# An edge's attention weights kept in its gathered row, one weighted sum of two 261-column products a step, and ScalarE's weighting placed first

## The chip, the core and the metric

The kernel runs on one core of a Trainium2 chip. A core has TensorE (matrix products, PE in the profile, its weight loads PEld), VectorE (DVE), ScalarE (ACT), GpSimd (POOL) and SyncE (SP, which only starts transfers), each with its own instruction stream; they meet through semaphores. The metric is device time in microseconds of one execution, the median of several.

## What is computed

Four layers run over 3125 nodes of width 512 and 53125 directed edges. The change lies in the first, a graph attention with 8 heads of 64:

```
K = (x @ Wk + bk).reshape(-1, H, DK)
Q = (x @ Wq + bq).reshape(-1, H, DK)
V = (x @ Wv + bv).reshape(-1, H, DV)
senders, receivers = (edge_index[0], edge_index[1])
att = jnp.einsum('mhd,mhd->mh', Q[receivers], K[senders]) / np.sqrt(DK).astype(np.float32)
att = jnp.exp(att + 3.0 - att.max())
ssum = jax.ops.segment_sum(att, receivers, num_segments=N)
denom = ssum[receivers]
att = jnp.where(denom == 0, 0.0, att / jnp.where(denom == 0, 1.0, denom))
msg = att[..., None] * V[senders]
agg = jax.ops.segment_sum(msg, receivers, num_segments=N)
return agg.reshape(-1, H * DV) @ Wff + bff
```

After it come a small feed-forward network on nibbles, a three-layer graph convolution, for which the number of edges of each node is needed too, and a gated feed-forward layer.

## The kernel before, in words

The phases run one after the other. `place_edges` and `project` sort the edges by receiver tile (25 tiles of 125 nodes), compute Q (kept on chip) and K and V, and write K and V of each node side by side into a DRAM table `kv_d` of 1024 floats a row. `adjacency` prepares the later convolution. `attention` is the loop in question, and `after_attention` divides by the weights' sums.

`attention` goes over 232 **steps** of 256 edge slots, in two halves of 128 (one edge a partition); all edges of a step have receivers in one tile. Four steps make a **macro**, which shares one running maximum for the exponential. Each engine runs the same eight-step loop body, written as `slot(i, u)`, in which the stages of different steps stand one behind the other, so that slot u works on step u+2 at one end and on step u-5 at the other. "Slot 0" to "slot 3" below are the slots by u modulo 4.

- GpSimd gathers the K and V rows of step u by index into `kv` (8 steps deep), once the sum of step u-8 has been made.
- ScalarE makes the one-hot matrices of receivers (`distances`, `hots`), copies the turned one-hots from PSUM (`turn_onehots`), and in `weigh` multiplies the V rows of the second half of step u-5 by their weights, one head at a time: eight instructions. In slot 1 it also computes the shift and the weights of the macro that begins at step u-5 (`weights`), and in each slot it notes the shift (`note_shift`), for which it reads the step's tile number into a register.
- TensorE, in its slot: turns the one-hots of step u+1 (`transposes`), multiplies out each edge's Q row (`expand`, the "Q product", after a register load of the tile number), and sums step u-5 (`total`): one-hot times weighted V, 512 columns, into `psA`, and one-hot times weights, 9 columns (8 heads and a column of ones that counts edges), into `psE`. Each of these fp32 products shows as two records in the trace, so the two halves make four. In slot 0 it turns the lanes' maximum (`turn_top`), and in slot 1 it begins with `spread_top`, a tiny product that spreads the running maximum (the "spread").
- VectorE: multiplies Q by K (`multiply`), adds up each head (`reduce`, into the small tile `e`), in slot 3 takes the lanes' maximum (`lane_top`), in slot 0 the running one, weighs the first half of step u-4 (`weigh`) and adds the sums of step u-5 to the tile's accumulator `acc` (`add`), where the first step of a macro first scales what was there by `alpha`.

`psA` had two buffers, `psE` one:

```
pe.wait_ge(msg_ready, i + u + 1)
if not isinstance(i, int) or i + u >= 2:
    pe.wait_ge(added, i + u - 1)
```

and only ahead of the 9-column products `pe.wait_ge(added, i + u)`.

Of the kernel before, what the change touches and what calls it, by code (L numbers as in the profile page):

```python
# [45 lines left out]
U = 8  # L46
# [4 lines left out]
AW = D + H + 1  # L51
# [90 lines left out]
def build(nc, x, src, dst, Wk, bk, Wq, bq, Wv, bv, Wff, bff, Wa, ba, Ws, bs,  # L142
# [3 lines left out]
    kv_d = dram("kv_d", [N, 2 * D])  # L146
# [272 lines left out]
def project(nc, sb_in, ident, eps, x, xq, Wq, bq, Wk, bk, Wv, bv, kv_d, pos, edge_src, edge_dst,  # L419
# [3 lines left out]
    with phase(nc) as sem, ExitStack() as ph:  # L423
# [12 lines left out]
        kv = sb("kv", [P, 2, 2, D])  # L436
# [20 lines left out]
        def _(sp):  # L457
# [18 lines left out]
        @block.gpsimd  # L476
        def _(pool):
            nc.gpsimd.iota(chunk_i[:], [[1, SC]], base=0, channel_multiplier=0).then_inc(chunks_ready, 1)

        @block.vector  # L480
        def _(dve):
# [43 lines left out]
            def add_bias(i, n):  # L525
# [4 lines left out]
                to = xq[0:T, i * D:(i + 1) * D] if n == 0 else kv[0:T, s, n - 1]  # L530
# [373 lines left out]
def macro(i, u):  # L904

    return i // MAC + u // MAC


def attention(nc, sb_in, ident, iota_t, slot_src, slot_dst, step_tile, q, acc, rescale, kv_d, landed):
# [5 lines left out]
    with phase(nc, landed, 32 * NS // U) as sem, ExitStack() as ph:  # L915
        sb = sb_in(ph)
        index = sb("t_index", [P, 2, 2 * MAC], U32)
        kv = sb("t_kv", [P, U, 2, 2 * D])
# [3 lines left out]
        e = sb("t_e", [P, U * 2, H + 1])  # L922
# [9 lines left out]
        psA = ph.enter_context(nc.psum_tensor("t_psA", [P, 2, D], F32))  # L932
# [3 lines left out]
         here_ready, run_ready, spread, shift_ready, w_ready, msg_ready, summed, added, cleared, noted, half_ready, final_ready) = (  # L936
# [3 lines left out]
                                    "half_ready", "final_ready"))  # L940
# [3 lines left out]
        def _(pool):  # L944
            def gather(i, u):
# [18 lines left out]
        def _(act):  # L964
# [16 lines left out]
            def weights(i, u):  # L981
# [4 lines left out]
                w = e[:, 2 * MAC * b:2 * MAC * (b + 1), 0:H]  # L986
# [4 lines left out]
            def weigh(i, u):  # L991
# [3 lines left out]
                for h in range(H):  # L995
                    rows = kv[:, u % U, 1, D + h * DH:D + (h + 1) * DH]
                    t = nc.scalar.mul(rows, rows, e[:, k, h:h + 1])  # L997
# [9 lines left out]
            def slot(i, u):  # L1007
                if u % MAC == 1 and live(i, u - MAC - 1):
                    weights(i, u - MAC - 1)
                if u % MAC == 0 and live(i, u + MAC):  # L1010
# [9 lines left out]
                if live(i, u - 5):  # L1020
                    weigh(i, u - 5)
# [14 lines left out]
        def _(pe):  # L1036
# [66 lines left out]
        def _(dve):  # L1103
            v = nc.vector

            def multiply(i, u):
                dve.wait_ge(landed[u % U], i * (32 // U) + u // U * 32 + 32)
                dve.wait_ge(q_ready, i + u + 1)
                rows = kv[:, u % U, :, 0:D]
                v.tensor_tensor(rows, psQ[:, u % 2], rows, ALU.mult).then_inc(prod, 1)  # L1110

            def reduce(i, u):
                dve.wait_ge(prod, i + u + 1)
                if not isinstance(i, int) or i + u >= U:
                    dve.wait_ge(summed, i + u - U + 1)
                k = 2 * (u % U)
                v.tensor_reduce(e[:, k:k + 2, 0:H], kv[:, u % U, :, 0:D].rearrange("p c (h d) -> p c h d", h=H),  # L1117
                                AX.X, ALU.add).then_inc(reduced, 1)

            def lane_top(i, u):  # L1120
                b = u // MAC % 2
                w = e[:, 2 * MAC * b:2 * MAC * (b + 1), 0:H]
# [1244 lines left out]
```

## Time and profile before

| | |
|---|---|
| median of 3 runs | 4558.7 us (4549.05 to 4573.35) |
| profiled execution | 4568.06 us, span on the core 4566.3 us |
| busy in the span | PE 3765.1, DVE 2543.5, ACT 1386.2, POOL 547.4 us |
| attention phase, first to last instruction | 1085.98 to 2254.41 us |
| mean granted TensorE clock | 0.945 |

An engine's busy time does not say that it sets the pace: that is read from the loop itself, by which wait ends last. Times in the trace are microseconds from the start of the span.

### The profile page before, as it was taken

How to read it: one execution, taken by the hardware profiler on the slowest of the kernel's cores; microseconds unless marked ns; L12 is line 12 of the kernel's file. 1: busy time of each engine (PE TensorE's matmuls, PEld its weight loads, DVE VectorE, ACT ScalarE, POOL GpSimd, SP SyncE). 2: the span in 40 equal slices, each digit the busy share in tenths (PEclk: the TensorE clock that was granted, in tenths of full speed). 3: DMA queues.
4: the chain of work that ended last, by engine and by line, in shares of the span. 5: the costliest groups of instructions: out<-in, count | busy, mean ns of one | idle time of the engine just before them, and what ended most of it. 6: DMA issues, size and time to landing. Idle time of an engine off the chain costs nothing. (4 is left out here: it accounts for less than half of the span.)

```text
span 4566.3 us, 62899 instructions
## 1 busy us (share of the span) xinstructions
PE 3765.1 (82%) x16697; PEld 2589.7 (57%) x16698; DVE 2543.5 (56%) x5771; ACT 1386.2 (30%) x4318; POOL 547.4 (12%) x541
## 2 busy tenths in 40 slices
PE   0188886677999999999767928998998999599999
PEld 0155554333444444444442216897897789498988
DVE  9787776887888778788693042343333221422221
ACT  0000001554767666677512311111111000312211
POOL 0000000002444344444231000000000000000000
PEclk9999998998999999999888959999999999799999
DMA  3110000235666666666410045567557554310100
GB/s 126 42 68 25 26 28 19 112 154 196 216 212 212 208 211 212 208 216 214 128 42 9 0 157 173 162 199 252 166 163 259 169 149 124 113 41 22 38 26 22
DMA packets 252779, 584.31 MB, mean 128 GB/s; under 512 B 24840, under 2 KB 120200, under 8 KB 251109
## 3 DMA queue, kind: packets, MB, share of 16 engines
q1 hardware_dynamic: 185829, 339.25, 22.9%
q0 software_dynamic: 66816, 243.30, 16.7%
q8 instruction: 80, 1.31, 0.1%
q14 instruction: 54, 0.44, 0.0%
HBM read 468.90 MB, written 113.56 MB: 128 GB/s over the span
## 5 line engine op out<-in xcount | busy, mean ns | idle before, releaser
L1862 PE MATMUL psA<-adj,x_hi 125*128 125x500 f32 (+1 forms) x2100 | 775.5, 369 | 132.5 <-DMA adj<-adj_d 131.6
L1862 PE MATMUL psA<-adj,x_lo 125*128 125x500 f32 (+1 forms) x2100 | 772.6, 368 | 0.0
L954 POOL DMA_INDIRECT t_kv<-kv_d,t_index x464 | 465.5, 1003 | 1003.7 <-PE t_psE L1082 585.6
L1862 PEld LDWEIGHTS psA<-adj,x_hi 125*128 125x128 f32 x2100 | 399.1, 190 | 183.6 <-DMA adj<-adj_d 134.5
L1075 PE MATMUL t_psA<-t_kv,t_oh 128*125 128x512 f32 x928 | 483.1, 623 | 12.8 <-issue 1.6
L1051 PE MATMUL t_psQ<-q,t_ohT 125*128 x928 | 462.2, 622 | 30.8 <-issue 29.9
L997 ACT ACTIVATE t_kv<-t_kv,t_e 128x64 f32<-128x64 f32 x1856 | 465.4, 336 | 0.0
L1862 PEld LDWEIGHTS psA<-adj,x_lo 125*128 125x128 f32 x2100 | 399.2, 190 | 46.2
L1956 DVE TENSOR_TENSOR z_lo<-psA,z_hi 128x500 fp32r<-128x500 f32 (+1 forms) x84 | 46.5, 615 | 601.8 <-ACT z_hi L1910 601.8
L1110 DVE TENSOR_TENSOR t_kv<-t_psQ,t_kv 128x1024 f32<-128x1024 f32 x232 | 283.8, 1223 | 127.5 <-PE t_psQ L1051 125.8
L1075 PEld LDWEIGHTS t_psA<-t_kv,t_oh 128*125 128x125 f32 x928 | 165.8, 193 | 264.4 <-ACT t_kv L997 142.0
L1117 DVE TENSOR_REDUCE t_e<-t_kv 128x16 f32<-128x1024 f32 x232 | 283.2, 1221 | 8.5
L784 PE MATMUL a_ps<-onehot 128*128 128x512 f16 x544 | 204.8, 414 | 91.3 <-DVE onehot L876 91.2
L1910 ACT CAST z_hi<-psA 128x500 fp32r<-128x500 f32 (+1 forms) x84 | 38.6, 547 | 794.9 <-PE psA L1862 794.9
L1051 PEld LDWEIGHTS t_psQ<-q,t_ohT 125*128 125x128 f32 x928 | 160.6, 193 | 157.6 <-issue 156.9
L874 DVE TENSOR_SCALAR onehot<-a_row,a_item_code 128x640 f16<-128x640 f16 x544 | 207.7, 382 | 42.9 <-PE a_ps L786 26.6
L1082 PEld LDWEIGHTS t_psE<-t_e,t_oh 128*125 128x125 f32 x928 | 138.1, 189 | 113.0 <-issue 112.0
L2224 DVE TENSOR_TENSOR hid<-sg,psU 128x376 f32<-128x376 f32 (+1 forms) x99 | 51.2, 517 | 266.4 <-ACT sg L2286 266.4
L497 DVE TENSOR_SCALAR p_hot<-chunk,chunk_of 128x464 f16<-128x464 f16 x416 | 138.6, 333 | 108.1 <-PE psS L580 106.2
L1141 DVE TENSOR_TENSOR t_kv<-t_kv,t_e 128x512 f32<-128x512 f32 x232 | 158.6, 684 | 59.1 <-ACT t_alpha L988 59.1
L1693 PE MATMUL psM<-w_qkv_lo,yT_hi 128*125 128x512 f32 x300 | 138.4, 461 | 61.3 <-DVE q L531 61.3
L580 PE MATMUL psS<-p_hot 128*128 128x464 f16 x832 | 185.7, 368 | 0.0
(408 smaller groups left out, 6801.8 us busy)
## 6 DMA issues: line engine op xcount, KB each, us to landing
adj<-adj_d SPq DMA_DIRECT2D x300, 250.0 KB, 2.7
adj<-adj_d SPq DMA_DIRECT2D x225, 188.0 KB, 2.5
adj_d<-slab SPq DMA_DIRECT2D x4, 6250.0 KB
adj_d<-slab SPq DMA_DIRECT2D x3, 4700.0 KB
member<-key_d SPq DMA_DIRECT2D x8, 1664.0 KB, 19.7
hi_d<-st_hi SPq DMA_DIRECT2D x50, 256.0 KB, 2.0
lo_d<-st_lo SPq DMA_DIRECT2D x50, 256.0 KB, 2.3
x_hi<-hi_d SPq DMA_DIRECT2D x10, 1280.0 KB, 12.0
```

What stands on the lines that cost most here:

```text
L497: v.tensor_scalar(hot[:, r, 0:SC], chunk[:], chunk_of[:, k:k + 1], None, ALU.is_equal)
L580: t = nc.tensor.matmul(psS[:, a, 0:SC], hot[:, r, SC + a * P:SC + (a + 1) * P], hot[:, r, 0:SC], start=(k == 0), stop=(k == EC - 1))
L784: nc.tensor.matmul(ps[:, bass.ds(at, 512)], onehot[:, u % OR, WS:WS + P], onehot[:, u % OR, 0:512], start=False, stop=True, skip_group_che ...
L874: v.tensor_scalar(onehot[:, u % OR, 0:WS], row[:].rearrange("p q r -> p (q r)"), item_code[:, bass.ds(i + u, 1)], None, ALU.is_equal)
L954: nc.gpsimd.indirect_dma_start(kv[:, u % U, h, :], None, kv_d, bass.IndirectOffsetOnAxis(ap=index[:, u // MAC % 2, col:col + 1], axis=0)). ...
L997: t = nc.scalar.mul(rows, rows, e[:, k, h:h + 1])
L1051: t = nc.tensor.matmul(psQ[:, u % 2, h, :], ohT[0:T, u % 2, h * P:(h + 1) * P], q[0:T, bass.ds(tile * D, D)], start=True, stop=True)
L1075: nc.tensor.matmul(psA[0:T, u % 2, :], oh[:, u % U, h, :], kv[:, u % U, h, D:2 * D], start=(h == 0), stop=(h == 1))
L1110: v.tensor_tensor(rows, psQ[:, u % 2], rows, ALU.mult).then_inc(prod, 1)
L1117: v.tensor_reduce(e[:, k:k + 2, 0:H], kv[:, u % U, :, 0:D].rearrange("p c (h d) -> p c h d", h=H), AX.X, ALU.add).then_inc(reduced, 1)
L1141: v.tensor_tensor(rows, rows, e[:, k, 0:H].rearrange("p (h o) -> p h o", o=1).to_broadcast([P, H, DH]), ALU.mult).then_inc(msg_ready, 1)
L1862: t = nc.tensor.matmul(psA[:, f, 0:w], xs[k][0:T, s, f * P:(f + 1) * P], ring[0:T, n % AR, 0:w], start=(s == 0 and k == 0), stop=(s == NT ...
```

## The change

The weights move from the tile `e` into the edge's own landed row. A row of `kv_d` grows from 1024 to 1034 floats: K (512), a one, eight places for weights, a zero, V (512). The one comes with the gather and counts the edge; `reduce`, the exponential and both weightings read and write the eight places in `kv`. So the 522 floats from the one to the end of V are one stretch, and `total` sums it in two products of 261 columns a half, into the two banks of `psA`, which has one buffer now; both wait for the addition of the step before. `add` becomes one instruction of 522 columns, but for a macro's first step, where the count must not be scaled: it is added aside into `kept`, the 522 columns are scaled and added, and the count is put back. `turn_top` no longer waits for the addition, `reduce` no longer for the sum of eight steps ago, the sum no longer for the running maximum. On ScalarE `weigh` moves to the front of the slot, behind `weights`. `acc` holds 522 columns a tile, and `after_attention` reads them at the new places.

```diff
+EH = 10
+KW = 2 * D + EH
+AW = D + EH
+AH = AW // 2
...
-    kv_d = dram("kv_d", [N, 2 * D])
+    kv_d = dram("kv_d", [N, KW])
...
+            sp.wait_ge(filled, 2)
...
+            nc.gpsimd.memset(kv[:, :, D:D + 1], 1.0).then_inc(filled, 1)
+            nc.gpsimd.memset(kv[:, :, D + 1:AW], 0.0).then_inc(filled, 1)
...
-        kv = sb("t_kv", [P, U, 2, 2 * D])
+        kv = sb("t_kv", [P, U * 2, KW])
-        e = sb("t_e", [P, U * 2, H + 1])
+        kept = sb("t_kept", [P, 1])
+        nought = sb("t_nought", [P, 1])
...
-        psA = ph.enter_context(nc.psum_tensor("t_psA", [P, 2, D], F32))
+        psA = ph.enter_context(nc.psum_tensor("t_psA", [P, 2, 512], F32))
...
             def slot(i, u):
                 if u % MAC == 1 and live(i, u - MAC - 1):
                     weights(i, u - MAC - 1)
+                if live(i, u - 5):
+                    weigh(i, u - 5)
...
                 if live(i, u - 5):
-                    weigh(i, u - 5)
                     note_shift(i, u - 5)
...
             def turn_top(i, u):
                 b = u // MAC % 2
                 pe.wait_ge(top_ready, macro(i, u) + 1)
-                if not isinstance(i, int) or i + u - 1 > 0:
-                    pe.wait_ge(added, i + u - 1)
...
             def total(i, u):
                 pe.wait_ge(msg_ready, i + u + 1)
-                if not isinstance(i, int) or i + u >= 2:
-                    pe.wait_ge(added, i + u - 1)
+                if not isinstance(i, int) or i + u >= 1:
+                    pe.wait_ge(added, i + u)
                 for h in range(2):
                     if h:
                         pe.wait_ge(half_ready, i + u + 1)
-                    nc.tensor.matmul(psA[0:T, u % 2, :], oh[:, u % U, h, :], kv[:, u % U, h, D:2 * D],
-                                     start=(h == 0), stop=(h == 1))
-                if not isinstance(i, int) or i + u >= 1:
-                    pe.wait_ge(added, i + u)
-                if u % MAC == MAC - 1 and live(i, u + 1):
-                    pe.wait_ge(run_ready, macro(i, u + 1) + 1)
-                for h in range(2):
-                    t = nc.tensor.matmul(psE[0:T, 0:H + 1], oh[:, u % U, h, :], e[:, 2 * (u % U) + h, :],
-                                         start=(h == 0), stop=(h == 1))
+                    for a in range(2):
+                        t = nc.tensor.matmul(psA[0:T, a, 0:AH], oh[:, u % U, h, :],
+                                             kv[:, 2 * (u % U) + h, D + a * AH:D + (a + 1) * AH],
+                                             start=(h == 0), stop=(h == 1))
                 t.then_inc(summed, 1)
...
             def reduce(i, u):
                 dve.wait_ge(prod, i + u + 1)
-                if not isinstance(i, int) or i + u >= U:
-                    dve.wait_ge(summed, i + u - U + 1)
...
-                part, weight, count = (acc[0:T, bass.ds(tile * AW + o, w)] for o, w in ((0, D), (D, H), (D + H, 1)))
+                part = acc[0:T, bass.ds(tile * AW, AW)].rearrange("p (a w) -> p a w", a=2)
                 if u % MAC == 0:
-                    v.scalar_tensor_tensor(out=part, in0=part, scalar=alpha[0:T, b:b + 1], in1=psA[0:T, u % 2, :],
-                                           op0=ALU.mult, op1=ALU.add)
-                    v.scalar_tensor_tensor(out=weight, in0=weight, scalar=alpha[0:T, b:b + 1], in1=psE[0:T, 0:H],
-                                           op0=ALU.mult, op1=ALU.add)
-                    v.tensor_tensor(count, count, psE[0:T, H:H + 1], ALU.add).then_inc(added, 1)
+                    count = acc[0:T, bass.ds(tile * AW, 1)]
+                    v.tensor_tensor(kept[0:T], count, psA[0:T, 0, 0:1], ALU.add).then_inc(kept_ready, 1)
+                    dve.wait_ge(kept_ready, 2 * macro(i, u) + 1)
+                    v.scalar_tensor_tensor(out=part, in0=part, scalar=alpha[0:T, b:b + 1], in1=psA[0:T, :, 0:AH],
+                                           op0=ALU.mult, op1=ALU.add).then_inc(kept_ready, 1)
+                    dve.wait_ge(kept_ready, 2 * macro(i, u) + 2)
+                    v.tensor_tensor(count, kept[0:T], nought[0:T], ALU.add).then_inc(added, 1)
                 else:
-                    both = acc[0:T, bass.ds(tile * AW + D, H + 1)]
-                    v.tensor_tensor(part, part, psA[0:T, u % 2, :], ALU.add)
-                    v.tensor_tensor(both, both, psE[0:T, 0:H + 1], ALU.add).then_inc(added, 1)
+                    v.tensor_tensor(part, part, psA[0:T, :, 0:AH], ALU.add).then_inc(added, 1)
```

What stands on TensorE in a slot 2 of the loop, first before and then with the change: the transposes (`t_psT`), the register load (`TENSOR_LOAD` and what belongs to it), the Q product (`t_psQ`) and the sum.

```order
L1042 MATMUL t_psT<-ident,t_oh 125x128 x2
L1046 ISA
L1046 TENSOR_LOAD step_tile
L1046 ISA x2
L1051 ISA
L1051 MATMUL t_psQ<-q,t_ohT 128x512 x2
L1075 MATMUL t_psA<-t_kv,t_oh 125x512 x2
L1082 MATMUL t_psE<-t_e,t_oh 125x9 x2
```

```order
L1050 MATMUL t_psT<-ident,t_oh 125x128 x2
L1054 ISA
L1054 TENSOR_LOAD step_tile
L1054 ISA x2
L1059 ISA
L1059 MATMUL t_psQ<-q,t_ohT 128x512 x2
L1082 MATMUL t_psA<-t_kv,t_oh 125x261 x4
```

The four products of a step stay four; the two 9-column ones are gone and the two wide ones have become four of 261, all into `t_psA`.

On ScalarE, a plain slot of the loop (here `t_off` are the distances, `t_oh` the one-hots, `t_ohT` their turned copy; the eight `t_kv` rows are the weighting; the register load belongs to `note_shift`), before:

```order
L883 ISA
L883 ACTIVATE t_off<-iota_t,slot_dst 128x125
L883 ISA
L883 ACTIVATE t_off<-iota_t,slot_dst 128x125
L973 COPY t_ohT<-t_psT 125x256
L976 REGISTER_ALU
L978 REGISTER_ALU
L979 ACTIVATE t_oh<-t_off 128x250
L997 ACTIVATE t_kv<-t_kv,t_e 128x64 x8
L1002 ISA
L1002 TENSOR_LOAD step_tile
L1002 ISA x2
```

and now:

```order
L1004 ACTIVATE t_kv<-t_kv 128x64 x8
L889 ISA
L889 ACTIVATE t_off<-iota_t,slot_dst 128x125
L889 ISA
L889 ACTIVATE t_off<-iota_t,slot_dst 128x125
L980 COPY t_ohT<-t_psT 125x256
L983 REGISTER_ALU
L985 REGISTER_ALU
L986 ACTIVATE t_oh<-t_off 128x250
L1009 ISA
L1009 TENSOR_LOAD step_tile
L1009 ISA x2
```

The eight multiplications stood behind the copy of the turned one-hots and cover the register load; now they stand at the slot's front, ahead of distances and copy, and the register load follows the one-hots directly.

On VectorE, the weighting and the addition of a macro's first step in slot 1, before:

```order
L1141 TENSOR_TENSOR t_kv<-t_kv,t_e 128x512
L1146 ISA
L1146 TENSOR_LOAD step_tile
L1146 ISA x2
L1149 REGISTER_ALU
L1152 ISA
L1152 SCALAR_TENSOR_TENSOR acc<-acc,t_alpha,t_psA 125x512
L1154 ISA
L1154 SCALAR_TENSOR_TENSOR acc<-acc,t_alpha,t_psE 125x8
L1156 ISA
L1156 TENSOR_TENSOR acc<-acc,t_psE 125x1
```

and now:

```order
L1141 TENSOR_TENSOR t_kv<-t_kv 128x512
L1146 ISA
L1146 TENSOR_LOAD step_tile
L1146 ISA x2
L1149 REGISTER_ALU
L1153 ISA
L1153 TENSOR_TENSOR t_kept<-acc,t_psA 125x1
L1154 ISA
L1155 SCALAR_TENSOR_TENSOR acc<-acc,t_alpha,t_psA 125x522
L1157 REGISTER_ALU
L1158 TENSOR_TENSOR acc<-t_kept,t_nought 125x1
```

Three instructions into three stretches of `acc` became a count aside, one wide instruction and the count put back; the second and the third now each wait for the one before (`kept_ready`).

## Rows read from the trace of the kernel before

**Rows 1.** Busy time in two stretches: us, PE, PEld, DVE, ACT, POOL (instructions), clock, DMA share, GB/s

```profile
1200.00:2200.00 1000.00, 930.05 (x2983) 458.59 (x2982) 808.95 (x1268) 700.53 (x2833) 407.46 (x406) 0.98 0.67 212
...
1648.70:1650.70 2.00, 2.00 (x4) 0.69 (x3) 0.48 (x2) 2.00 (x10) 0.62 (x1) 0.50 0.84 233
```

**Rows 2.** Timeline around one macro: start, length, engine, line, operation, [idle before <-releaser]

```profile
1622.43 0.22 DVE L1124 TENSOR_TENSOR t_e<-t_e,t_empty 128x64 f32<-128x64 f32 x1 [0.16 <-DVE t_e L1117]
...
1626.88 0.38 PE L1066 MATMUL t_psT<-t_run,t_one 1*128 1x1 f32 x2
...
1628.52 0.35 ACT L973 COPY t_ohT<-t_psT 125x256 f32<-125x256 f32 x1
...
1628.68 1.98 PE L1051 MATMUL t_psQ<-q,t_ohT 125*128 x4 [0.52 <-issue]
...
1630.70 1.23 DVE L1110 TENSOR_TENSOR t_kv<-t_psQ,t_kv 128x1024 f32<-128x1024 f32 x1 [0.95 <-PE t_psQ L1051]
...
1633.65 2.00 ACT L997 ACTIVATE t_kv<-t_kv,t_e 128x64 f32<-128x64 f32 x8
...
1633.69 0.74 DVE L1152 SCALAR_TENSOR_TENSOR acc<-acc,t_alpha,t_psA 125x512 f32 x1
...
1634.48 0.15 DVE L1156 TENSOR_TENSOR acc<-acc,t_psE 125x1 f32 x1
...
1634.59 2.24 PE L1075 MATMUL t_psA<-t_kv,t_oh 128*125 128x512 f32 x4
...
1636.67 0.50 PE L1082 MATMUL t_psE<-t_e,t_oh 128*125 128x9 f32 x4
...
1637.03 0.46 PE L1042 MATMUL t_psT<-ident,t_oh 128*125 128x128 f32 x2
...
1637.33 1.88 PE L1051 MATMUL t_psQ<-q,t_ohT 125*128 x4
...
1639.04 2.25 PE L1075 MATMUL t_psA<-t_kv,t_oh 128*125 128x512 f32 x4
...
1639.24 1.22 DVE L1110 TENSOR_TENSOR t_kv<-t_psQ,t_kv 128x1024 f32<-128x1024 f32 x1 [0.70 <-PE t_psQ L1051]
...
1641.78 1.98 PE L1051 MATMUL t_psQ<-q,t_ohT 125*128 x4
...
1643.05 0.69 DVE L1159 TENSOR_TENSOR acc<-acc,t_psA 125x512 f32 x1
...
1643.87 0.27 PE L1060 MATMUL t_psE<-ident,t_top 128*1 128x128 f32 x1
...
1644.05 1.98 PE L1075 MATMUL t_psA<-t_kv,t_oh 128*125 128x512 f32 x4
...
1646.29 0.38 PE L1066 MATMUL t_psT<-t_run,t_one 1*128 1x1 f32 x2
```

**Rows 3.** Timeline of TensorE elsewhere: short products back to back

```profile
2632.11 1.85 PE L1573 MATMUL ps<-h,w3p 128*4 128x250 f32 x8 [0.75 <-ACT r3T L1521]
...
2999.73 0.33 PE L1862 MATMUL psA<-adj,x_hi 125*128 125x376 f32 x1
2999.89 0.33 PE L1862 MATMUL psA<-adj,x_lo 125*128 125x376 f32 x1
```

**Rows 4.** Timeline: first and last of 58 shift rows, and a slow Q product

```profile
1108.98 0.17 ACT L984 ACTIVATE t_shift<-t_psT 128x1 f32<-128x1 f32 x1 [2.34 <-PE t_psT L1066]
...
1648.13 3.61 PE L1051 MATMUL t_psQ<-q,t_ohT 125*128 x4 [0.56 <-issue]
...
2241.31 0.17 ACT L984 ACTIVATE t_shift<-t_psT 128x1 f32<-128x1 f32 x1 [5.60 <-PE t_psT L1066]
```

**Rows 5.** Page: group of gather issues, then DMA issues: KB, us to landing

```profile
L954 POOL DMA_INDIRECT t_kv<-kv_d,t_index x464 | 465.5, 1003 | 1003.7 <-PE t_psE L1082 585.6
adj<-adj_d SPq DMA_DIRECT2D x300, 250.0 KB, 2.7
...
h<-g_d SPq DMA_DIRECT2D x13, 256.0 KB, 2.8
```

More of the change, by code:

```diff
@@ L50 @@
 AHEAD = 2 * MAC
-AW = D + H + 1
+EH = 10
+KW = 2 * D + EH
+AW = D + EH
+AH = AW // 2
 GE = 160
@@ L435, in project @@
         yT_lo = sb("yT_lo1", [P, 2, KT * T], F32R)
-        kv = sb("kv", [P, 2, 2, D])
+        kv = sb("kv", [P, 2, KW])
         chunk_i = sb("chunk_i", [P, SC], I32)
@@ L935, in attention @@
         (index_ready, turn, off_ready, oh_ready, ohT_psum, ohT_ready, q_ready, prod, reduced, masked, top_ready, topT,
-         here_ready, run_ready, spread, shift_ready, w_ready, msg_ready, summed, added, cleared, noted, half_ready, final_ready) = (
+         here_ready, run_ready, spread, shift_ready, w_ready, msg_ready, summed, added, cleared, noted, half_ready, kept_ready, final_ready) = (
             sem("t_" + n) for n in ("index_ready", "turn", "off_ready", "oh_ready", "ohT_psum", "ohT_ready", "q_ready",
@@ L995, in weigh @@
                 for h in range(H):
-                    rows = kv[:, u % U, 1, D + h * DH:D + (h + 1) * DH]
-                    t = nc.scalar.mul(rows, rows, e[:, k, h:h + 1])
+                    rows = kv[:, k, AW + h * DH:AW + (h + 1) * DH]
+                    t = nc.scalar.mul(rows, rows, kv[:, k, D + 1 + h:D + 2 + h])
                 t.then_inc(half_ready, 1)
@@ L1108, in multiply @@
                 dve.wait_ge(q_ready, i + u + 1)
-                rows = kv[:, u % U, :, 0:D]
+                rows = kv[:, 2 * (u % U):2 * (u % U) + 2, 0:D]
                 v.tensor_tensor(rows, psQ[:, u % 2], rows, ALU.mult).then_inc(prod, 1)
@@ L1113, in reduce @@
                 dve.wait_ge(prod, i + u + 1)
-                if not isinstance(i, int) or i + u >= U:
-                    dve.wait_ge(summed, i + u - U + 1)
                 k = 2 * (u % U)
-                v.tensor_reduce(e[:, k:k + 2, 0:H], kv[:, u % U, :, 0:D].rearrange("p c (h d) -> p c h d", h=H),
+                v.tensor_reduce(kv[:, k:k + 2, D + 1:D + 1 + H],
+                                kv[:, k:k + 2, 0:D].rearrange("p c (h d) -> p c h d", h=H),
                                 AX.X, ALU.add).then_inc(reduced, 1)
@@ L1121, in lane_top @@
                 b = u // MAC % 2
-                w = e[:, 2 * MAC * b:2 * MAC * (b + 1), 0:H]
+                w = kv[:, 2 * MAC * b:2 * MAC * (b + 1), D + 1:D + 1 + H]
                 dve.wait_ge(reduced, i + u + MAC)
@@ L1138, in weigh @@
                 dve.wait_ge(w_ready, macro(i, u) + 1)
-                rows = kv[:, u % U, 0, D:2 * D].rearrange("p (h d) -> p h d", h=H)
                 k = 2 * (u % U)
-                v.tensor_tensor(rows, rows, e[:, k, 0:H].rearrange("p (h o) -> p h o", o=1).to_broadcast(
+                rows = kv[:, k, AW:KW].rearrange("p (h d) -> p h d", h=H)
+                v.tensor_tensor(rows, rows, kv[:, k, D + 1:D + 1 + H].rearrange("p (h o) -> p h o", o=1).to_broadcast(
                     [P, H, DH]), ALU.mult).then_inc(msg_ready, 1)
@@ L1178, in _ @@
             v.tensor_scalar(empty[:], slot_dst[:, 0:SC], 0.0, LOW, ALU.is_lt, ALU.mult)
-            v.memset(e[:], 1.0)
+            v.memset(nought[:], 0.0)
             v.memset(one[:], 1.0)
@@ L1320, in _ @@
             c = Chain(dve, chain)
-            nc.vector.tensor_scalar(dis[0:T, :], tiles[:, :, AW - 1], 1.0, None, ALU.add).then_inc(deg_sqrt, 1)
-            den = tiles[:, :, D:D + H]
+            nc.vector.tensor_scalar(dis[0:T, :], tiles[:, :, 0], 1.0, None, ALU.add).then_inc(deg_sqrt, 1)
+            den = tiles[:, :, 1:1 + H]
             common = rescale[0:T, :].rearrange("p (t o) -> p t o", o=1).to_broadcast([T, NT, H])
```

16 lines of the change are left out of this document (8 added, 8 removed).

## Prediction

> **What bounds the kernel now.** I read the page's slices first, then the stretch that the change touches by busy time, then one period of it in order of time. The attention loop lies between about 1086 and 2254 us; outside it nothing gains or loses more than a few memsets and 40 bytes a row. In its middle 1000 us TensorE is busy 930, VectorE 809, ScalarE 701, the clock stands at 0.98 and the DMA engines at 0.67 [rows 1]: TensorE's order of work sets the pace, and the gather does not.
>
> The loop repeats every four steps (a macro), 58 times. I take the macro between the "spread" products at 1626.88 and 1646.29: 19.41 us [rows 2]. Slot 1 begins with the spread. Its Q product starts 1.80 us later (1628.68), since ScalarE's shift and a register load stand between; VectorE's multiply follows at 1630.70. Slot 2 shows what the change attacks: its four big sum records begin at 1634.59, the four of 9 columns at 1636.67, the next transposes at 1637.03. That is 2.08 + 0.36 us, where four big records back to back take 1.71 (1637.33 to 1639.04). The 0.37 between is the second half waiting for ScalarE, whose eight multiplications run from 1633.65 to 1635.65. In slot 0 TensorE has issued its Q product by 1641.78 + 1.71 = 1643.49 and stands still until VectorE's addition (from 1643.05) is over; only at 1643.87 goes the transpose of the top, at 1644.05 the sum [rows 2].
>
> **The change, part by part.** *Sum on TensorE.* Four records of 512 and four of 9 columns become eight of 261. Eight records of 250 columns of the same type took 1.85 us, one of them 0.37 from start to end, so they start (1.85 - 0.37) / 7 = 0.211 apart [rows 3]; times 261/250 that is 0.220, and eight are 1.75 us. Those had weights of 4 columns, ours have 125. That a full weight load hides under so short a product I read from the adjacency products: 376 columns with 128 x 125 weights each, 0.16 apart [rows 3]. Upper bound: 2.08, as if the loads came through. A sum that starts after a stall pays 0.10 more: slot 0's four big records take 1.98, four that start without one 1.88 (1637.33) [rows 2].
>
> *ScalarE first.* The weighting now stands ahead of the one-hot copy, so it is over before the Q product ends, and the 0.37 goes. What it pushes back is that copy, for which the next slot's transposes wait. ScalarE is busy 701 us for some 203 steps, 3.5 us a step [rows 1], and TensorE's step comes to 4.7 below. It is tightest in slot 1, where the weighting needs weights that the spread has just released: the copy now ends at 1628.87, 2.0 after the spread; with the eight multiplications (2.0) ahead of it, and 0.2 for their own wait, that is 4.2, and slot 2's transposes come at 5.3. One microsecond of cover: no cost. Without it each 0.1 us late would cost 58 x 0.1 = 6 us.
>
> *One sum buffer in place of two.* Before, a step's big products waited for the addition two steps back, and only the 9-column ones for the last. Now the whole sum waits for the last addition, and behind it on TensorE stand the next transposes and the next Q product, for which VectorE's multiply waits. VectorE's slot is multiply, reduce, weighting, addition, so the addition comes late. I lay one macro out along the chain that then ends last, from rows 2: spread to Q product 1.80; to slot 1's multiply 2.02; to the macro's addition 2.99 (1630.70 to 1633.69); that addition 1.25 (below); release of TensorE 0.10 (the big addition of slot 0 ends at 1643.74 and the transpose starts 0.13 later, a short one between); sum 1.75 + 0.10; transposes 0.30; Q product to slot 3's multiply 1.91 (1637.33 to 1639.24); multiply to addition, with the lanes' top between, 3.81 (to 1643.05); addition 0.70 (0.69 for 512 columns); release 0.10; sum 1.85; next spread. Total 18.68.
>
> Counted from the other end: slot 2's sum would be ready 7.4 after the spread and goes at 8.2, slot 0's waits about 1.0, so 1.8 us of standing still is new. The sums save 0.69 in slots 2 and 3 (2.44 - 1.75), 0.49 in slot 0 (1644.05 to 1646.29, less 1.75), 0.32 in slot 1, and the 0.38 of slot 0's stall is in the 1.0: 2.19 + 0.38 - 1.84 = 0.73, the same. Slots 1 and 3 find their addition done a little ahead.
>
> *The macro's addition* was a multiply-add of 0.74 and two short ones behind it, overlapped. Now a 1-column add (0.15 [rows 2]), a 522-column multiply-add (0.75) and a 1-column add each wait for the one before. Lower bound 1.13, with gaps of 0.04; upper 1.40: the 0.16 that an instruction waits behind the reduce it depends on [rows 2], between each two, and a little register work. I take 1.25, the middle. The Trainium skill, "VectorE: DVE Perf Modes", section "The DRAIN you can't avoid", says that a semaphore after each instruction costs nothing extra; by it the addition would be an estimated 1.05 and the macro 18.48, 12 us less over the kernel. The 0.16 speaks against it.
>
> *Rows of 4136 bytes.* Same 256 rows a step, 1% more bytes. A pitch that is no multiple of 256 bytes is no slower where the trace has one: 250.0 KB of adjacency (2000-byte rows) in 2.7 us, 256.0 KB of 2048-byte rows in 2.8 [rows 5]. At 0.67 of the engines a step's transfers fill 0.67 x 4.85 = 3.3 us, and two issues of 1.0 us fill GpSimd for 2.0 [rows 5]; both stay under the new step of 4.67, which is their cover.
>
> *Rest.* The dropped waits (turn of the top behind the addition, reduce behind the sum) lie on no ending chain: slot 0's sum still waits for the same addition. At the loop's end some five steps run without Q products and now alternate sum and addition, at about 0.6 us more each: 3 us lost. The projection stores 40 bytes more a row behind VectorE's work: nothing.
>
> **Sum.** 19.41 - 18.68 = 0.73 us, 58 times: 42 us, less 3: 39. The profiled execution took 4568.06 (span 4566.3); minus 39 is 4529. It stood 9.4 above the median of 4558.7, so the median becomes **4520**.
>
> **Rivals.**
> *More is gained (0.14).* In some macros the granted clock falls to 0.50, the 1.2 GHz level, at slot 1: the Q product that took 1.98 at 1628.68 takes 3.61 [rows 1, 2, 4]. Fifty-eight shift rows run from 1108.98 to 2241.31, and 11 of the distances between neighbours are 21.2 instead of 19.4 to 19.5. Before such a fall TensorE had issued nothing large from the sum's 9-column records to the Q product, 0.43 + 1.80 us (2.24 from slot 0's sum to the spread, less 1.81). The 0.43 goes. If no fall is left, that is 11 x 1.7 = 19 us more; with the lower bound of the addition and no restart cost (0.12 + 0.20, 58 times: 19), 4482.
> *Nothing is gained (0.22).* The new wait eats all. With the addition at 1.40 and both sums of the chain at 2.08 the macro is 18.68 + 0.15 + 0.66 = 19.49, and with the 3 us at the end 4566; halfway there, 4543. For it: VectorE's chain is the loop then, and each 0.1 us in it costs 6 us. Against it: rows 3.
> *Slower through the clock (0.10).* The same place the other way: the sum's two new stalls, 0.8 and 1.0, leave TensorE doing less, and the fall may come in every macro. Each costs 1.7 us; it takes back the gain from 11 + 39/1.7 = 34 macros of 58. In all 58 the time is 4520 + 47 x 1.7 = 4600. Against it: the empty stretch just ahead of the Q product gets shorter, and sums stand between the stalls.
> *The gather bounds (0.04).* If a row went out in two pieces and an issue took 2.6 us, a step would be 5.2 us against a mean of (2241.31 - 1108.98) / 57 / 4 = 4.97 now: 53 us, 4612; it decides from about 5.0. No row here shows a software-issued row over 4096 bytes. The Trainium skill, "DMA: Bandwidth & Descriptors", section "SWDGE vs HWDGE vs iDMA", puts a packet at 4096 bytes "preferably", which is the ground for this one.
>
> **How the numbers follow.** The forecast has 0.50, with its own range of 4500 to 4540: restart and addition between their bounds, a few clock falls either way. A measurement of this kernel tells about 0.5%, 23 us, from no change. Faster by more: most of the forecast, all of the first rival, a little of "nothing": 0.63. Within: most of "nothing" and the forecast's upper end: 0.23. Slower: the clock, the gather, or a cost beyond its bound: 0.14. The range of 4484 to 4560 reaches over the first two rivals and leaves out the last two and some 5 in 100 besides.
>
> **What would show it.** Sum records 0.22 apart and no weight load waiting for ScalarE; a new wait of TensorE's sum for VectorE's addition in slots 2 and 0, of 0.8 and 1.0 us, none in slots 1 and 3; shift rows 18.7 apart. Wrong would be: records 0.26 apart; a macro's addition over 1.4; transposes waiting for ScalarE's copy; most distances with 1.7 us of clock in them; multiplies waiting for a landing.

## The result, and the profile after

The changed kernel takes **4509.8 us** (median of 4 runs, 4505.83 to 4510.61) against 4558.4 of the kernel before beside it: a ratio of 0.9889, 95% interval 0.9861 to 0.9916, 1.1% or 48.6 us faster. The forecast was 4520 in a range of 4484 to 4560.

The middle of the loop, first, in the view that [rows 1] showed of before (the same stretch and columns: us, busy time of PE, PEld, DVE, ACT and POOL, clock, DMA share, GB/s):

```profile
1200.00:2200.00 1000.00, 853.85 (x3107) 531.86 (x3105) 831.76 (x1166) 735.71 (x2948) 407.56 (x413) 1.00 0.68 219
```

TensorE's 930 have become 854, although more macros fit into the stretch: the 9-column products are gone, and stalls have come. The clock is 1.00 instead of 0.98. Now one macro of the timeline (start, length, engine, line, operation, idle before and its releaser), as in [rows 2]; the spread is now L1072, the sum L1082, the Q product L1059, the macro's addition L1153 to L1158:

```profile
1615.57 0.38 PE L1072 MATMUL t_psT<-t_run,t_one 1*128 1x1 f32 x2
...
1617.43 1.98 PE L1059 MATMUL t_psQ<-q,t_ohT 125*128 x4 [0.58 <-issue]
...
1619.24 1.93 PE L1082 MATMUL t_psA<-t_kv,t_oh 128*125 128x261 f32 x8
...
1619.26 0.35 ACT L980 COPY t_ohT<-t_psT 125x256 f32<-125x256 f32 x1
...
1619.44 1.23 DVE L1111 TENSOR_TENSOR t_kv<-t_psQ,t_kv 128x1024 f32<-128x1024 f32 x1 [1.04 <-PE t_psQ L1059]
...
1621.01 0.38 PE L1050 MATMUL t_psT<-ident,t_oh 128*125 128x128 f32 x2
...
1622.44 0.15 DVE L1153 TENSOR_TENSOR t_kept<-acc,t_psA 125x1 f32<-125x1 f32 x1
1622.62 0.76 DVE L1155 SCALAR_TENSOR_TENSOR acc<-acc,t_alpha,t_psA 125x522 f32 x1
...
1623.42 0.16 DVE L1158 TENSOR_TENSOR acc<-t_kept,t_nought 125x1 f32 x1
...
1623.72 2.00 PE L1082 MATMUL t_psA<-t_kv,t_oh 128*125 128x261 f32 x8 [0.61 <-DVE acc L1158]
...
1625.56 0.38 PE L1050 MATMUL t_psT<-ident,t_oh 128*125 128x128 f32 x2
...
1625.78 1.88 PE L1059 MATMUL t_psQ<-q,t_ohT 125*128 x4
...
1627.70 1.22 DVE L1111 TENSOR_TENSOR t_kv<-t_psQ,t_kv 128x1024 f32<-128x1024 f32 x1 [0.50 <-PE t_psQ L1059]
...
1631.64 0.70 DVE L1160 TENSOR_TENSOR acc<-acc,t_psA 125x522 f32 x1 [0.22 <-issue]
...
1632.49 2.00 PE L1082 MATMUL t_psA<-t_kv,t_oh 128*125 128x261 f32 x8 [1.01 <-DVE acc L1160]
...
1634.42 0.38 PE L1072 MATMUL t_psT<-t_run,t_one 1*128 1x1 f32 x2
```

Read along the chain that the prediction laid out:

| step | forecast | measured |
|---|---|---|
| spread to Q product | 1.80 | 1.86 |
| to slot 1's multiply | 2.02 | 2.01 |
| to the macro's addition | 2.99 | 3.00 |
| that addition | 1.25 | 1.14 |
| release of TensorE | 0.10 | 0.14 |
| sum and its restart, to the transposes | 1.85 | 1.84 |
| transposes, to the Q product | 0.30 | 0.22 |
| to slot 3's multiply | 1.91 | 1.92 |
| to the addition, over the lanes' top | 3.81 | 3.94 |
| that addition | 0.70 | 0.70 |
| release | 0.10 | 0.15 |
| sum and restart, to the next spread | 1.85 | 1.93 |
| macro | 18.68 | 18.85 |

The next macro is 18.61, mostly since there the addition of slot 3 comes 3.81 behind the multiply and the sum 0.05 behind that addition's end (3.94 and 0.15 here, where the addition stands idle 0.22 for its register load); the two lengths alternate through the loop, mean 18.73. The waits of the stretch 1200:2140 (engine, line, releaser: us in total, times, longest) hold 50 macros:

```profile
PE t_psA L1082 <- DVE acc L1160: 45.6, 51, 1.0
...
PE t_psA L1082 <- DVE acc L1158: 30.7, 50, 0.6
```

Once a macro the sum waits 0.6 for the macro's addition and 0.8 to 1.0 for the addition ahead of slot 0's sum, nowhere else. No weight load waits for ScalarE; in the kernel before, the stretch 1200:2100 had

```profile
PEld t_psA L1075 <- ACT t_kv L997: 113.2, 172, 0.9
```

The first and the last of 58 shift rows, which answer to [rows 4], and the loop's end:

```profile
1108.58 0.17 ACT L991 ACTIVATE t_shift<-t_psT 128x1 f32<-128x1 f32 x1 [2.34 <-PE t_psT L1072]
...
2177.90 0.17 ACT L991 ACTIVATE t_shift<-t_psT 128x1 f32<-128x1 f32 x1 [5.42 <-PE t_psT L1072]
...
2180.35 3.67 PE L1082 MATMUL t_psA<-t_kv,t_oh 128*125 128x261 f32 x8 [2.49 <-DVE acc L1160]
...
2194.47 0.15 DVE L1189 TENSOR_SCALAR t_final<-t_shift 128x1 f32<-128x1 f32 x1
```

Between the two shift rows, 57 distances are 63 us shorter in sum than before. From the second distance on none carries a clock fall: the granted clock is 0.50 in a part of the first (1108.7:1115.0) and 1.00 from its end to 2180. So 63 us are two things: 0.72 us in every macro (19.45 to 18.73, 41 us), and long distances that are gone, the 11 with a fall of 1.7 (19 us) and some 3 us in the first two and the last. The forecast had the first and had assumed the second unchanged.

### The profile page after: what moved, and what is told of

The parts are those of the page before. It is cut to its first block and busy times, and to the rows that moved or that the text cites. A ratio compares the mean times of both kernels' runs of the same rounds, so it can differ in the third digit from the quotient of the medians.

```text
span 4504.0 us, 62263 instructions
## 1 busy us (share of the span) xinstructions
PE 3628.5 (81%) x16697; PEld 2640.9 (59%) x16698; DVE 2533.4 (56%) x5597; ACT 1394.8 (31%) x4318; POOL 541.1 (12%) x543
## 3 DMA queue, kind: packets, MB, share of 16 engines
q0 software_dynamic: 66816, 245.68, 16.9%
## 5 line engine op out<-in xcount | busy, mean ns | idle before, releaser
L1082 PE MATMUL t_psA<-t_kv,t_oh 128*125 128x261 f32 x1856 | 459.5, 390 | 91.9 <-DVE acc L1160 56.0
L1082 PEld LDWEIGHTS t_psA<-t_kv,t_oh 128*125 128x125 f32 x1856 | 339.6, 188 | 270.8 <-issue 184.7
L1059 PE MATMUL t_psQ<-q,t_ohT 125*128 x928 | 447.5, 605 | 31.0 <-issue 30.9
L1004 ACT ACTIVATE t_kv<-t_kv 128x64 f32<-128x64 f32 x1856 | 467.7, 334 | 7.7 <-issue 5.8
L1116 DVE TENSOR_REDUCE t_kv<-t_kv 128x16 f32<-128x1024 f32 x232 | 281.9, 1215 | 6.0
L1059 PEld LDWEIGHTS t_psQ<-q,t_ohT 125*128 125x128 f32 x928 | 158.8, 191 | 155.4 <-issue 155.4
L1141 DVE TENSOR_TENSOR t_kv<-t_kv 128x512 f32<-128x512 f32 x232 | 159.0, 686 | 38.3 <-ACT t_alpha L995 38.3
L790 PEld LDWEIGHTS a_ps<-onehot 128*128 128x128 f16 x544 | 54.4, 100 | 180.0 <-issue 140.5
```

The source lines that it names most:

```text
L790: nc.tensor.matmul(ps[:, bass.ds(at, 512)], onehot[:, u % OR, WS:WS + P], onehot[:, u % OR, 0:512], start=False, stop=True, skip_group_che ...
L1004: t = nc.scalar.mul(rows, rows, kv[:, k, D + 1 + h:D + 2 + h])
L1059: t = nc.tensor.matmul(psQ[:, u % 2, h, :], ohT[0:T, u % 2, h * P:(h + 1) * P], q[0:T, bass.ds(tile * D, D)], start=True, stop=True)
L1082: t = nc.tensor.matmul(psA[0:T, a, 0:AH], oh[:, u % U, h, :], kv[:, 2 * (u % U) + h, D + a * AH:D + (a + 1) * AH], start=(h == 0), stop=(h ...
L1116: v.tensor_reduce(kv[:, k:k + 2, D + 1:D + 1 + H], kv[:, k:k + 2, 0:D].rearrange("p c (h d) -> p c h d", h=H), AX.X, ALU.add).then_inc(red ...
L1141: v.tensor_tensor(rows, rows, kv[:, k, D + 1:D + 1 + H].rearrange("p (h o) -> p h o", o=1).to_broadcast([P, H, DH]), ALU.mult).then_inc(ms ...
```

## The experiments

Each time is a median, the ratio one to the kernel before on the same chip, with its 95% interval.

**The two parts apart.** First the changed kernel with ScalarE's weighting back in its old place:

```diff
 def slot(i, u):
...
-    if live(i, u - 5):
-        weigh(i, u - 5)
...
     if live(i, u - 5):
+        weigh(i, u - 5)
         note_shift(i, u - 5)
```

> The changed kernel, but ScalarE's eight multiplications stand at the slot's end again, behind the one-hots, as before the change. Theory (the sum now waits for the last addition, and ScalarE's old place is just early enough for that): the sum of slot 2 starts 8.15 us after the spread and its second half 0.9 later, at 9.05, while the multiplications in their old place ended 8.77 after the spread; the order of ScalarE is worth less than 0.1 us a macro, 4506 to 4516 us, and TensorE's wait for ScalarE inside a sum stays under 0.1. Rival (both parts carry the gain): the 0.37 us waits come back in slots 2 and 3, 0.7 a macro, 58 times 41: about 4550.

Measured: 4510.7 us, 0.9892 (0.9864 to 0.9919), macros of 18.61 and 18.85 as in the changed kernel. A wait for ScalarE of 0.49 is there all the same, in slot 3, where under 0.1 was expected; its timeline:

```profile
1627.58 2.27 PE L1081 MATMUL t_psA<-t_kv,t_oh 128*125 128x261 f32 x8
...
1628.70 0.73 PEld L1081 LDWEIGHTS t_psA<-t_kv,t_oh 128*125 128x125 f32 x4 [0.49 <-ACT t_kv L1004]
...
1632.57 2.00 PE L1081 MATMUL t_psA<-t_kv,t_oh 128*125 128x261 f32 x8 [0.56 <-DVE acc L1159]
```

The sum takes 2.27 instead of 1.93, slot 0's stall behind it shrinks from 1.01 to 0.56, and the macro keeps its length: the wait is paid out of the time that TensorE would have stood still for VectorE. In the changed kernel ScalarE's new order is worth nothing. The other part alone, in the kernel before: the same lines moved the other way:

```diff
 def slot(i, u):
...
+    if live(i, u - 5):
+        weigh(i, u - 5)
...
     if live(i, u - 5):
-        weigh(i, u - 5)
         note_shift(i, u - 5)
```

> The kernel before with one part of the change: ScalarE's eight multiplications first in the slot; sums of 512 and of 9 columns and both sum buffers as before. Theory: the 0.37 us waits in slots 2 and 3 go, but part of it comes back as a longer wait for the addition in slot 0, because VectorE's multiply and addition of the slots behind don't come earlier by as much: 0.3 us a macro, 18 us, about 4540, with clock falls (macros 1.7 longer) as before, 5 to 11. Rival 1: the whole 0.7 is gained, 4518. Rival 2: nothing, 4558, because the addition of slot 0 is the bound already.

Measured: 4539.5 us, 0.9952 (0.9936 to 0.9969); macros without a clock fall 19.08 (before 19.45), 11 falls among 54. Both 0.37 us waits are gone from its timeline, and TensorE now stands still longer for the addition ahead of slot 0's top, 0.69 in place of the 0.38 that the prediction read from 1643.49 to 1643.87:

```profile
1614.41 0.27 PE L1061 MATMUL t_psE<-ident,t_top 128*1 128x128 f32 x1 [0.69 <-DVE acc L1161]
```

So nearly half of the 0.74 that it saves comes back as that wait, as the theory had it. The parts don't add up: ScalarE's order is worth 0.37 a macro, 21 us, by itself, and nothing on top of the merged sum.

**The clock.** The kernel before, with two products behind the spread that nothing needs:

```diff
     spread_top(i, u - MAC - 1)
+    for h in range(2):
+        nc.tensor.matmul(psA[:, (u - 5) % 2, 0:2 * T], ident[:], oh[:, (u - 5) % U], start=True, stop=True)
     pe.wait_ge(shift_ready, macro(i, u - MAC - 1) + 1)
```

> The kernel before with two products of 250 columns right behind the spread, which write a sum buffer that the sum then starts anew; nothing waits for them. They fill about 0.85 us of the 1.8 us in which TensorE had nothing large to do. Theory (that stretch is what ends in a clock fall): no macro of 21.2 us is left, all distances stand at 19.4 to 19.5, and the runs come to about 4549, the lowest of the kernel before, within 5 us of each other. Rival (the falls have another cause, or chance): some 5 to 11 macros of 21.2, 4558. If the products push the Q product back, at most 0.1 a macro, 6 us more, in either case.

Measured: 4544.3 us, 0.9967 (0.9955 to 0.9980), 10 runs between 4540.8 and 4546.6, where 16 of the kernel before ran from 4545.5 to 4568.5. From the third on, the distances are 19.40 and 19.50 in turn, the two values that before had where its clock stood; none is longer. Its timeline at one spread:

```profile
1615.47 0.38 PE L1066 MATMUL t_psT<-t_run,t_one 1*128 1x1 f32 x2
1615.78 1.11 PE L1090 MATMUL t_psA<-t_oh,ident 128*128 128x250 f32 x4
...
1617.27 1.98 PE L1051 MATMUL t_psQ<-q,t_ohT 125*128 x4 [0.16 <-issue]
```

The Q product keeps its place (1.80 behind the spread) and its 1.98. So the falls had cost the kernel before 4562.3 - 4544.3 = 18 us in the median, an estimated ten of 1.7 each. That their number also spread its runs (23 us from lowest to highest, 5.8 here) is likely, but only the profiled execution shows them one by one. The counterpart, the changed kernel with a longer stretch:

```diff
     spread_top(i, u - MAC - 1)
-    pe.wait_ge(shift_ready, macro(i, u - MAC - 1) + 1)
+    pe.wait_ge(w_ready, macro(i, u - MAC - 1) + 1)
```

> The changed kernel, but in slot 1 TensorE waits until ScalarE has finished the weights (shift, exponential, alpha) and not only the shift: the stretch between the spread and the Q product grows from 1.86 to about 2.3 us. It lies on the chain that ends last, so 0.45 us a macro are lost in any case: 26 us, about 4536. Theory (the length of that stretch decides on clock falls): macros with a Q product of 3.6 us come back, in a fifth of the macros or more, each 1.7 more: 4555 to 4635. Rival (the falls of before came from something else, the short 9-column products for one): no such macro, 4536.

Measured: 4591.5 us, 1.0076 (1.0048 to 1.0104). Macros without a fall are 19.18 and 19.42 in turn, mean 19.30 (0.57 more, 33 us); 36 of 54 are longer, by up to 1.7. One of them in the timeline, and two microseconds of its Q product in the columns of the first fence (clock 0.50, the 1.2 GHz level):

```profile
1613.22 2.03 PE L1082 MATMUL t_psA<-t_kv,t_oh 128*125 128x261 f32 x8 [0.78 <-DVE acc L1160]
...
1615.18 0.38 PE L1072 MATMUL t_psT<-t_run,t_one 1*128 1x1 f32 x2
...
1616.57 0.45 PE L1050 MATMUL t_psT<-ident,t_oh 128*125 128x128 f32 x2 [1.02 <-ACT t_alpha L995]
1617.61 3.67 PE L1059 MATMUL t_psQ<-q,t_ohT 125*128 x4 [0.58 <-issue]
```

```profile
1617.70:1619.70 2.00, 2.00 (x3) 0.97 (x4) 0.31 (x1) 1.83 (x7) 0.53 (x1) 0.50 0.78 219
```

No 9-column product is left here, and the falls are back: they go with the stretch in which TensorE issues nothing large, and not with the short products. From the end of the sum's large products (its start and 1.84, as at 1623.72; 1.81 for the old four) to the Q product it is 2.3 us before (1645.86 to 1648.13), 1.9 in the changed kernel (1634.33 to 1636.24), 2.5 here (1615.06 to 1617.61). Why 11 or 36 of 54 macros fall, and not all that have such a stretch, no run here shows.

**The gather.** Rows of 4608 bytes, the rest filled with zeros that nothing reads:

```diff
-KW = 2 * D + EH
+KW = 2 * D + EH + 118
...
```

> The changed kernel with gathered rows of 4608 bytes in place of 4136: 118 columns of zeros behind V, stored and gathered but never read. Theory (the gather is hidden): the DMA engines' share in the loop goes from 0.68 to about 0.76, VectorE's multiply waits for no landing, the macros stay at 18.7, 4508 to 4515. Rival (the rows' transfers are near their bound at a step of 4.7 us): waits for landings, 0.1 us a step or more, 4535 and above.

Measured: 4510.6 us, 0.9885 (0.9863 to 0.9908), macros 18.61 and 18.85. Its window 1200:2100, in the columns of the first fence:

```profile
1200.00:2100.00 900.00, 779.08 (x2835) 484.31 (x2834) 759.18 (x1060) 672.70 (x2692) 380.92 (x385) 1.00 0.76 252
```

and on its page the software-issued queue (packets, MB, share):

```profile
q0 software_dynamic: 66816, 273.71, 18.1%
```

The engines' share goes to 0.76 (0.71 in the same stretch of the changed kernel) and the time does not move: the gather is covered. The 66816 packets are those of the kernel before, so a row of 4608 bytes still goes out in one. Rows of 5120 bytes would have asked more of the engines, but with them the loop's tensors don't fit into SBUF (the one-hots need 8000 bytes a partition and 7888 are left), so what the gather does above 0.76 stays open.

**The new wait and the addition.** The macro's addition as one instruction, without the two that keep the count from being scaled:

```diff
-    v.tensor_tensor(kept[0:T], count, psA[0:T, 0, 0:1], ALU.add).then_inc(kept_ready, 1)
...
     v.scalar_tensor_tensor(out=part, in0=part, scalar=alpha[0:T, b:b + 1], in1=psA[0:T, :, 0:AH],
-                           op0=ALU.mult, op1=ALU.add).then_inc(kept_ready, 1)
-    dve.wait_ge(kept_ready, 2 * macro(i, u) + 2)
-    v.tensor_tensor(count, kept[0:T], nought[0:T], ALU.add).then_inc(added, 1)
+                           op0=ALU.mult, op1=ALU.add).then_inc(added, 1)
```

> The changed kernel, with the macro's addition as its one wide instruction alone: the count is scaled with the rest, and the two 1-column additions that kept it are left out. Theory (the addition of slot 1 lies on the chain that ends last): 1.14 us become 0.76, so 0.38 us a macro, 22 us: 4488. Rival (VectorE catches up where it waits for the Q product, and TensorE's stall in slot 2 is not the end of the chain): 4510.

Measured: 4486.4 us, 0.9843 (0.9826 to 0.9859); macros of 18.22 and 18.36, 0.44 less. Every tenth of the addition is 6 us, as a link of the ending chain must be. Two sum buffers, without the last 10 of the 522 columns:

```diff
-    pe.wait_ge(added, i + u)
+    pe.wait_ge(added, i + u - 1)
...
-        for a in range(2):
-            t = nc.tensor.matmul(psA[0:T, a, 0:AH], oh[:, u % U, h, :],
-                                 kv[:, 2 * (u % U) + h, D + a * AH:D + (a + 1) * AH],
-                                 start=(h == 0), stop=(h == 1))
+        t = nc.tensor.matmul(psA[0:T, u % 2, :], oh[:, u % U, h, :], kv[:, 2 * (u % U) + h, D:2 * D],
+                             start=(h == 0), stop=(h == 1))
...
```

> The changed kernel, but a half is summed in one product of 512 columns into one of two sum buffers in turn, and the sum waits for the addition two steps back, as before; the last 10 columns of V are left out of the sum. Theory (the single sum buffer is what TensorE's new stalls of 0.6 us in slot 2 and 0.8 to 1.0 in slot 0 come from): both stalls go; slot 2 gives 0.6, slot 0 only 0.4, since the spread then waits for VectorE's running top: 1.0 a macro, 58: 4452, and the macro 17.7. Rival (VectorE's own chain is the loop, the stalls only show it): 4500 to 4510.

Measured: 4464.1 us, 0.9791 (0.9775 to 0.9807). Macros without a fall are 17.61 (17.7 expected); but 14 of 54 carry one of 1.4 us again, 20 us that the theory did not have. Its stretch without a large product is 2.2 to 2.4 us. Its waits in 1200:2100 hold none of the sum for an addition; in their place the spread waits for the running top, and the sum for VectorE's weighting:

```profile
PEld t_psT L1072 <- DVE t_run L1133: 59.7, 51, 1.3
PEld t_psA L1081 <- DVE t_kv L1139: 57.8, 112, 0.8
```

**A faster version.** If VectorE's late addition holds the loop, it can be had earlier without a second buffer. VectorE's slot:

```diff
 def slot(i, u):
+    if u % MAC and live(i, u - 4):
+        weigh(i, u - 4)
     if live(i, u):
         multiply(i, u)
...
-    if live(i, u - 4):
+    if u % MAC == 0 and live(i, u - 4):
         weigh(i, u - 4)
```

> The changed kernel, with VectorE's weighting of a step ahead of the multiply in slots 1, 2 and 3 (in slot 0 it must stay behind, since its weights come only after the spread). Theory (the addition comes late because the weighting stands ahead of it, while VectorE is idle 1.0 us before the multiply of slot 1 and 0.5 before that of slot 3): the macro's addition starts 0.6 earlier, the one of slot 3 1.1, and the macro shrinks by 1.1 to 17.6: 4446. Rival (the weighting delays the multiply of slots 2 and 3 by as much as the addition gains): 4510, or more by up to 0.2 a macro, 4522.

Measured: 4478.7 us, 0.9820 (0.9804 to 0.9837), macros 18.13: 0.6 gained of the 1.1 expected. The stall of slot 2 is gone; slot 0's is not, and its timeline says why:

```profile
1617.85 0.70 DVE L1160 TENSOR_TENSOR acc<-acc,t_psA 125x522 f32 x1 [0.82 <-issue]
...
1618.69 2.00 PE L1082 MATMUL t_psA<-t_kv,t_oh 128*125 128x261 f32 x8 [1.00 <-DVE acc L1160]
```

VectorE stands idle 0.82 before the addition and waits for no engine: it loads the register that says which tile to add to, and the weighting that used to cover this has moved away. So the load was moved too, behind the reduce and ahead of the lanes' top:

```diff
+def load_tile(i, u):
+    return dve.value_load(step_tile[0:1, bass.ds(i + u, 1)], min_val=0, max_val=NT - 1)
...
-    tile = dve.value_load(step_tile[0:1, bass.ds(i + u, 1)], min_val=0, max_val=NT - 1)
...
     if live(i, u):
         reduce(i, u)
+    if live(i, u - 5):
+        tile = load_tile(i, u - 5)
+    if live(i, u):
         if u % MAC == MAC - 1:
             lane_top(i, u - MAC + 1)
```

> The kernel with VectorE's weighting ahead of the multiply in slots 1 to 3, and VectorE's register load of the step's tile behind the reduce, ahead of the lanes' top, in place of right ahead of the addition. Theory (in that kernel the addition of slot 3 stood idle 0.7 to 0.8 us, because the load that the weighting had covered was laid open): the addition comes 0.6 earlier, the macro falls from 18.12 to 17.5: 4444. Rival (the load takes its time wherever it stands, or TensorE is the bound by then): 4470 to 4479.

Measured: 4430.5 us, 0.9707 (0.9691 to 0.9723), macros 17.34, 0.79 less where 0.6 was expected. The addition of slot 3 now follows the lanes' top at once:

```profile
1610.34 0.22 DVE L1128 TENSOR_REDUCE t_top<-t_kv 128x1 f32<-128x64 f32 x1
...
1610.53 0.70 DVE L1162 TENSOR_TENSOR acc<-acc,t_psA 125x522 f32 x1
```

The same on TensorE in the changed kernel, where the stretch from spread to Q product has 0.58 of "issue" at one place:

```diff
-def expand(i, u):
-    tile = pe.value_load(step_tile[0:1, bass.ds(i + u, 1)], min_val=0, max_val=NT - 1)
+def load_tile(i, u):
+    return pe.value_load(step_tile[0:1, bass.ds(i + u, 1)], min_val=0, max_val=NT - 1)
+
+def expand(i, u, tile):
...
 def slot(i, u):
+    if live(i, u):
+        tile = load_tile(i, u)
     if u % MAC == 1 and live(i, u - MAC - 1):
         spread_top(i, u - MAC - 1)
...
```

> The changed kernel, but TensorE loads the tile's register at the slot's front, ahead of the spread, and not between transposes and Q product. Theory (of the 1.86 us between spread and Q product of slot 1 some 0.7 is that load, which can't run ahead through the wait for the shift): the stretch falls to 1.15 us, slot 1's multiply comes 0.7 earlier (VectorE is idle 1.0 there), the macro is 18.0, 4469, and no clock falls. Rival (the load stands in the way of the spread by as much, or VectorE is the bound): 4505 to 4510.

Measured: 4464.5 us, 0.9783 (0.9766 to 0.9799), macros 17.96, and 1.11 from spread to Q product in place of 1.86. And all three edits (weighting, VectorE's load, TensorE's load) together:

> The changed kernel with all three: VectorE's weighting ahead of the multiply in slots 1 to 3, VectorE's register load behind the reduce, TensorE's ahead of the spread. Theory: 17.5 from the first two, and of the 0.7 of the third the 0.43 that VectorE is still idle ahead of slot 1's multiply: 17.1 us a macro, 4420. Rival (VectorE, busy 15.6 of each macro, and its waits are the bound): 17.5, 4444, as without TensorE's load moved.

Measured: **4388.8 us**, 0.9616 (0.9600 to 0.9632), macros 16.58, no clock fall in the loop's middle: better than both kernels. Its timeline:

```profile
1604.85 0.38 PE L1074 MATMUL t_psT<-t_run,t_one 1*128 1x1 f32 x2
...
1605.96 1.92 PE L1061 MATMUL t_psQ<-q,t_ohT 125*128 x4
...
1621.36 0.38 PE L1074 MATMUL t_psT<-t_run,t_one 1*128 1x1 f32 x2
```

Spread to Q product is 1.11 here. Moving TensorE's load gives 0.76 on top of the other two, as much as alone (0.77), where 0.43 was expected: VectorE's idle time ahead of slot 1's multiply was no bound. A likely reason, which no run tests by itself, is that VectorE's additions and multiplies of the slots behind move up with the Q product.

## Why the prediction was right, and where it was not

*What bounds the loop.* Right: not the gather (wider rows cost nothing), and after the change the chain over VectorE's multiplies and additions. The two additions are links of it: shortening one by 0.38 gave 0.44 a macro, taking the wait for both away 1.1. That the layout's total came within 0.05 of the mean is in part luck: its largest misses, 0.11 too much for the macro's addition and 0.13 too little ahead of slot 3's, cancel.

*Sum of 261 columns.* Right: 1.77 from a sum that didn't stall to the transposes behind it (1619.24 to 1621.01), forecast 1.75 (eight of its 0.220 are 1.76); the weight loads are hidden, as the adjacency products of [rows 3] had said.

*One sum buffer.* Right in place, nearly in size: 0.6 and 0.8 to 1.0, forecast 0.8 and 1.0, none in slots 1 and 3. Without the wait the macro is 17.61, so the single buffer costs 1.1 us a macro, and the change keeps 0.72 of what it would otherwise have gained, 1.8.

*ScalarE first.* The cover held: in slot 1 the copy of the turned one-hots ends 4.0 behind the spread (1619.26 + 0.35) and the transposes come at 5.4, forecast 4.2 and 5.3. But the step credited the lost 0.37 us waits of slots 2 and 3 to the gain ("the sums save 0.69 in slots 2 and 3"). With the sum waiting for the addition they cost nothing, with or without this edit. The layout along the chain didn't hold them, so its total was right; the count "from the other end" came to the same 0.73, because what it booked as saved there stands again in the stalls that it booked as lost.

*The macro's addition.* Mis-sized by 0.11: 1.14, forecast 1.25, lower bound 1.13. The 1-column add starts at 1622.44, the next instruction 0.18 later, and the third 0.04 after the second's end. The row of the wrong kind had been taken for the gap: the 0.16 stands behind a wide reduce. The Trainium skill, "VectorE: DVE Perf Modes", section "The DRAIN you can't avoid" (a semaphore after each instruction costs nothing extra), was nearer: the 1.05 estimated by it missed by 0.09. But the trace does not agree with "nothing extra": before, three instructions of 0.74, 0.21 (L1154, from 1634.35) and 0.15 with no wait between them overlapped and took 0.94 (1633.69 to 1634.63), and now three of 0.15, 0.76 and 0.16 take 1.14. What the addition won, the releases (0.14 and 0.15 for 0.10), the register load ahead of slot 3's addition and the restart before the spread took back: 18.73 for 18.68.

*The loop's end.* Last shift row to the last instruction on VectorE: 16.6 us, in the filled kernel before 11.7 (2218.71 to 2230.37). So 4.9 are lost, forecast 3. Some 1.7 of them are a clock fall: behind a stall of 2.49 the sum at 2180.35 takes 3.67 in place of 2.00, at a granted clock of 0.54 in 2180.5:2184.0, while the filled kernel's clock stood at 1.00 to 2230. Sum and addition in turn cost the other 3.2.

*The sum.* 57 times 0.72 less 4.9 is 36, and from the kernel before without its falls it measures 4544.3 - 4509.8 = 34.5; the forecast had 39. The rest of the 48.6, 14 us, is the clock (18 against the 4562.3 of the kernel before's 16 runs). So 4520 was 10 too high by two misses that partly cancel: 14 that it left out and 4.5 that it counted too many.

*The step that failed* is "a few clock falls either way": the forecast left the falls as they were and gave their end to the rival "more is gained" with 0.14. In the loop's middle they all went. The ground stood in the prediction (nothing large from the 9-column records to the Q product, of which the 0.43 goes), and both clock runs bear it out: filling the stretch removes the falls from the kernel before, stretching it brings them back to the changed one. The rival's 4482 was not reached. Its 11 falls were those of the profiled execution, which stood 9.4 above the median; at the median the falls were worth 14 and not 19. And its other half, an addition at the lower bound and no restart cost, gained nothing in sum. "Slower through the clock" did not come: the stalls of 0.6 and 1.0 lie between large products and end in no fall; only the one of 2.49 at the loop's end does.

*Rows of 4136 bytes.* Right. For packets the Trainium skill, "DMA: Bandwidth & Descriptors", section "SWDGE vs HWDGE vs iDMA", gives 4096 bytes "preferably"; 4136 and 4608 went whole here by the profile's count of packets, so by these runs the preference is no limit.

## What to carry to other kernels

Lay out one period as a chain from a release to the same release of the next period, with each link's row, and ask of every saved wait whether it is a link; a saving that is none shows up as a longer wait elsewhere. When an instruction is moved, look at what it covered: the register loads of this loop, laid open behind a wait, showed as 0.5 to 0.8 us each, and no longer showed where they were moved ahead of it or behind work that still ran. Count the periods that are longer than the others before forecasting: where TensorE's clock falls in some of them, the length of its stretch without a large product is a term of the sum.

## What the runs showed of the hardware

The falls of TensorE's clock from 2.4 to 1.2 GHz went with how long it had issued nothing large: 1.1 us of products that nobody reads are worth 18 us to the kernel before, and some 0.6 us more of standing still cost the changed one about 49 us beside its own 33. A register load that stands behind an engine's wait showed as 0.58 ("issue") on TensorE and 0.82 on VectorE; ahead of the wait, or behind a wide instruction that still runs, it vanished, and these two moves of one line are worth more (4388.8 for 4478.7, 90 us) than the change that was studied.
